# One fused operation, sums of squares by TensorE and spread cosine tiles at the last attention tile of a graph network kernel

### What is the reference?

```python
for b in range(BLOCKS):
    ...
    score = jnp.tanh(jnp.einsum('hnd,hmd->hnm', q, k))
    att = jnp.einsum('hnm,hmd->hnd', score, v)
    att = att.transpose(1, 0, 2).reshape(N, H)
    x = x + jax.nn.relu(att @ ffn_w[b].T + ffn_b[b])
fenzi = x @ x.T
fl = jnp.sqrt(jnp.sum(x * x + 1e-06, axis=1, keepdims=True))
cos_sim = jax.nn.softmax(fenzi / (fl @ fl.T), axis=-1)
top_v, top_i = jax.lax.top_k(cos_sim, TOPK)
cw = jax.nn.softmax(top_v, axis=-1)
neighbor_sess = jnp.sum(cw[..., None] * x[top_i], axis=1)
```

### What was edited?

For the last tile of the second block, VectorE prepares -bias and y + bias, and one operation computes max(ps, -bias) + (y + bias), which equals relu(ps + bias) + y. The squares are taken from that column tile, and TensorE multiplies them by a column of ones into bank 5. The copy to rows is done by ScalarE. Of the first block's cosines one tile stands before the turn to rows, three between the sums and the turn to columns, one after it, and the last tile after `unit_lo`; before it was two, then three, then the turn, then the last.

```diff
+        ones = sb("ones", 1)
+        minus_bias = sb("minus_bias", 1)
...
+            pool.memset(ones[:, :], 1.0).then_inc(consts_set, 1)
...
-            pool.wait_ge(consts_set, 1)
+            pool.wait_ge(consts_set, 2)
...
-            relu_of(1, TILES - 1, last_f)
+            def y_rows_of(job):
+                act.wait_ge(side_ready, job + 1)
+                copy(y_rows[:, N - TW:N], bank(7)).then_inc(side_done, 1)
...
-                    if u == TILES - 1:
+                    if u == 1:
+                        y_rows_of(last_f + 1)
+                    if u == TILES - 2:
                         unit_hi_of(TILES - 1, last_f + 2)
...
-            cosines(0, range(2))
+            pe.wait_ge(consts_set, 2)
+            cosines(0, range(1))
             y_to_rows(last_f + 1)
-            cosines(0, range(2, TILES - 1))
+            pe.wait_ge(y_squared, 3 * (TILES - 1) + 1)
+            for q in range(BPT):
+                mm = pe.matmul(bank(TILES - 1)[:, q:q + 1], exp_stage[:, q * P:(q + 1) * P], ones[:, :],
+                               start=True, stop=True)
+            mm.then_inc(sums_ready, 1)
+            cosines(0, range(1, TILES - 2))
             unit_to_columns(TILES - 1, last_f + 2)
+            cosines(0, [TILES - 2])
             pe.wait_ge(side_done, last_side)
             cosines(0, [TILES - 1])
...
+            last_y, last_sums = plane_y[:, N - TW:N], squares[:, BLOCKS - BPT:BLOCKS]
+            dve.tensor_scalar(minus_bias[:, :], ffnb_s[:, 1:2], -1.0, None, ALU.mult).then_inc(biased, 1)
+            dve.tensor_scalar(last_y, last_y, ffnb_s[:, 1:2], None, ALU.add).then_inc(biased, 1)
             att_of(1, TILES - 1)
-            y_of(1, TILES - 1)
-            rows_of(TILES - 1, last_f + 1)
+            dve.wait_ge(biased, 2)
+            dve.wait_ge(side_ready, last_f + 1)
+            dve.scalar_tensor_tensor(out=y_stage[:, :], in0=bank(7), scalar=minus_bias[:, :], in1=last_y,
+                                     op0=ALU.max, op1=ALU.add).then_inc(side_done, 1)
+            dve.wait_ge(side_done, last_f + 1)
+            dve.tensor_tensor(out=exp_stage[:, :], in0=y_stage[:, :], in1=y_stage[:, :],
+                              op=ALU.mult).then_inc(y_squared, 1)
+            dve.wait_ge(sums_ready, 1)
+            dve.tensor_scalar(last_sums, bank(TILES - 1)[:, 0:BPT], P * 1e-6, None, ALU.add).then_inc(y_squared, 2)
+            dve.wait_ge(side_done, last_f + 2)
             unit_of(TILES - 1, last_f + 2)
```

More of the change, by code:

```diff
@@ L182, in gnn_kernel @@
         relu_kept, k_hi_kept, q_hi_kept = sem("relu_kept"), sem("k_hi_kept"), sem("q_hi_kept")
-        y_squared = sem("y_squared")
+        y_squared, sums_ready, biased = sem("y_squared"), sem("sums_ready"), sem("biased")
         y_out, x_again = sem("y_out"), sem("x_again")
```

### Where does the old version spend its time?

The page is one execution under the profiler, slowest core; times in us unless marked ns, Lnnn a source line. Parts: engine busy times, 40 slices in busy tenths (PEclk is TensorE's granted clock), DMA queues, the critical chain, the costliest instruction groups (busy, mean ns, idle before and its releaser), DMA issues.

```text
span 1290.6 us, 17629 instructions
## 1 busy us (share of the span) xinstructions
PE 1248.1 (97%) x6030; PEld 782.3 (61%) x6030; DVE 697.2 (54%) x801; ACT 820.7 (64%) x945; POOL 171.1 (13%) x194
## 2 busy tenths in 40 slices
PE   9999999999999999999998599998999999999995
PEld 8677744444444445444446355554787878888774
DVE  4787600000000001110117999985889889888996
ACT  4676655556555555555656777772777777777773
POOL 0211000000000000000002444466200000000332
PEclk9999999999999999999998899999999999999998
DMA  7988400000000000000005255558688899999893
GB/s 245 340 290 283 151 1 1 1 1 1 1 1 20 31 1 9 9 9 1 9 9 179 74 153 143 155 155 274 205 280 301 311 317 332 335 321 328 308 316 113
DMA packets 66167, 193.93 MB, mean 150 GB/s; under 512 B 7424, under 2 KB 11264, under 8 KB 65984
## 3 DMA queue, kind: packets, MB, share of 16 engines
q1 hardware_dynamic: 62112, 184.51, 41.5%
q0 software_dynamic: 2704, 6.03, 1.7%
q10 hardware_dynamic: 1296, 2.62, 0.6%
HBM read 189.99 MB, written 3.15 MB: 150 GB/s over the span
## 4 chain that ended last, share of the span: by engine, by line
PE 84%; DVE 9%; issue 2%; DMA 2%; ACT 1%; POOL 1%; POOLq 0%; DVEq 0%; SPq 0%; ACTq 0%
PE ps L941 20%; PE ps L934 17%; PE ps L796 9%; PE ps L794 9%; PE ps L795 9%; PE ps L804 3%; DVE top_v L1441 3%; DVE top_i L1445 2%; PE ps L1075 2%; PE ps L1077 1%; PE ps L1076 1%; PE ps L821 1%; DMA raw_front<-in_adj_t 1%; PE ps L950 1%; PE ps L814 1%
## 5 line engine op out<-in xcount | busy, mean ns | idle before, releaser
L612 ACT ACTIVATE probs<-ps 128x1024 f32<-128x1024 f32 x288 | 271.5, 1032 | 149.7 <-PE ps L934 149.7
L1186 DVE TENSOR_TENSOR lo_cheb<-raw_cheb,hi_cheb 128x1024 fp32r<-128x1024 f32 x216 | 262.0, 1238 | 39.8 <-ACT hi_cheb L504 35.6
L504 ACT ACTIVATE hi_cheb<-raw_cheb 128x1024 fp32r<-128x1024 f32 x216 | 226.3, 1058 | 72.3 <-PE ps L796 57.8
L941 PE MATMUL ps<-probs,v_rows 128*64 128x512 f32 x1152 | 262.8, 598 | 0.0
L941 PEld LDWEIGHTS ps<-probs,v_rows 128*64 128x64 f32 x1152 | 76.3, 136 | 149.3 <-issue 124.3
L934 PE MATMUL ps<-q_hi,k_hi 64*128 64x512 f32 x576 | 122.7, 421 | 0.0
L794 PE MATMUL ps<-hi_cheb,a_hi 128*128 128x512 f32 x288 | 118.4, 411 | 0.4 <-DVE lo_cheb L1186 0.3
L934 PE MATMUL ps<-q_hi,k_lo 64*128 64x512 f32 x576 | 113.9, 389 | 0.0
L934 PE MATMUL ps<-q_lo,k_hi 64*128 64x512 f32 x576 | 113.6, 389 | 0.0
L796 PE MATMUL ps<-hi_cheb,a_lo 128*128 128x512 f32 x288 | 112.7, 391 | 0.0
L795 PE MATMUL ps<-lo_cheb,a_hi 128*128 128x512 f32 x288 | 112.4, 390 | 0.0
(11 more groups left out here) (166 smaller groups left out, 1826.3 us busy)
## 6 DMA issues: line engine op xcount, KB each, us to landing
raw_cheb<-in_adj_t SPq DMA_DIRECT2D x264, 512.0 KB, 5.0
raw_front<-in_adj_t SPq DMA_DIRECT2D x72, 512.0 KB, 4.9
adj_kept<-in_adj_t SPq DMA_DIRECT2D x6, 512.0 KB, 9.8
x_rows_s<-in_x_rows SPq DMA_DIRECT2D x6, 256.0 KB, 4.0
plane_x<-in_x_cols SPq DMA_DIRECT2D x6, 256.0 KB, 5.8
plane_x<-in_x_rows ACTq DMA_DIRECT2D x1, 1536.0 KB, 6.4
y_scratch<-y_rows SPq DMA_DIRECT2D x6, 256.0 KB, 2.3
out_rows<-out_stage POOLq DMA_DIRECT2D x5, 256.0 KB, 4.4
```

What stands on the lines that cost most here:

```text
L504: return act.activation(dst, src, ACT.Copy)
L612: act.activation(probs[g % PROBS], ps[:, HEADS * s * TW:HEADS * (s + 1) * TW], ACT.Tanh).then_inc(tanh_done, 1)
L941: mm = pe.matmul(bank(6)[h * DH:(h + 1) * DH, :], v_rows[b][:, g * P + h * DH:g * P + (h + 1) * DH], probs[g % PROBS][:, h * TW:(h + 1) * TW],
L1186: return dve.tensor_tensor(out=dst, in0=a, in1=b.bitcast(F32), op=ALU.subtract)
```

### How fast was the old version?

| | |
|---|---|
| time, median of three runs | 1292.4 us (1290.54 to 1292.47) |
| profiled execution | 1292.26 us, span 1290.6 us |
| mean granted TensorE clock | 0.987 |
| PE busy | 1248.1 us (97%) |
| DVE (VectorE) busy | 697.2 us (54%) |
| ACT (ScalarE) busy | 820.7 us (64%) |
| POOL (GpSimd) busy | 171.1 us (13%) |

### What happened to the run time?

Change in run time: -0.21%.

| | before | after |
|---|---|---|
| median of 22 runs | 1292.61 us | 1289.31 us |
| lowest, highest | 1289.78, 1294.54 us | 1287.21, 1293.73 us |
| profiled execution | 1292.26 us, span 1290.6 us | 1291.30 us, span 1289.6 us |

The ratio after to before is 0.9979, 95% interval 0.9973 to 0.9986: the kernel became 2.7 us faster, 1.8 to 3.5 us. The two medians lie 3.3 us apart, within that.

The account below looks back on a forecast made before the run. The prediction took one serial hand-over between engines as the bound: 2.2 us from pieces, plus 1.2 us if the clock stays full, 3.4 us in all; it took 3.1 us, giving 1289.3 us, range 1287.0 to 1291.3 us.

Parts of the forecast that it names:

- That what changes in this chain reaches the end whole: Last attention product to first row search: time saved in this serial hand-over between engines should reach the end whole.
- The pieces were said to have only 0.02 to 0.04 us between them: Hand-over after the last attention product: engines follow each other with only 0.02 to 0.04 us between pieces.
- The pieces taken away, predicted 2.2 us: Hand-over: relu, row copy and row reduction removed, 0.72 us each; sums added 0.7 us, overlapped squaring returned 0.7 us: 2.2 us.
- the sums, taken as no longer than the turn of the same blocks: Four products with a column of ones, added to the hand-over: bound 0.66 us, with hand-over 0.7 us.
- The fused operation saved 0.59 us and not 0.72 us: Hand-over: removing the ScalarE relu was to save 0.72 us with its hand-over.
- The clock, predicted 1.2 us: Full TensorE clock was to save 0.46 us at the last turn and about 0.7 us at the last tile's products.
- The reason given for it: Three cosine tiles between sums and last turn last about as long as GpSimd's root, so TensorE hardly idles.
- The way to the slower side, a later clock fall: Later TensorE-bound stage: some 6 us at half speed costs 3 us more than saved, 1295.4 us; slower given 0.06.

### Why was the prediction right, and where its terms were off?

**The main cause.** The kernel became 2.7 us faster (ratio 0.9979, 0.9973 to 0.9986) because the serial hand-over from the last attention product to the first row search became 2.64 us shorter, 13.23 us to 10.59 us. By pieces of the two traces:

| piece | before us | after us | saved us |
|---|---|---|---|
| end of feed-forward product to end of `y_stage` | 1.45 | 0.86 | 0.59 |
| to the end of the sums of squares | 3.09 | 2.11 | 0.98 |
| GpSimd's root, then scaling the rows | 1.92 | 2.00 | -0.08 |
| last turn, with hand-over | 1.18 | 0.71 | 0.47 |
| last tile's three products, with hand-over | 1.71 | 1.01 | 0.70 |

The other pieces differ by 0.02 us at most. So in these two traces 1.49 us come from fewer and overlapped pieces and 1.17 us from the clock.

**That what changes in this chain reaches the end whole: right for what was added to it.** With the products with the column of ones issued nine times, the chain was 10.25 us longer than before's and the time 11.8 us longer (10.0 to 13.7 us). In all nine traces (before, after and the seven variants) the first product of the next stage that TensorE had to wait for started 44.09 or 44.10 us after the first search, whatever the chain's length. The pieces were said to have only 0.02 to 0.04 us between them; already in the old kernel 0.18 us passed between the sums and GpSimd's root (685.78 to 685.96 us), and in the new one 0.19 us.

**The pieces taken away, predicted 2.2 us: right in kind, too large.** Measured 1.49 us. The term that was mis-sized most is the sums, taken as no longer than the turn of the same blocks, 0.66 us, with 0.7 us including the hand-over: they took 1.07 us. The fused operation saved 0.59 us and not 0.72 us: it took 0.76 us against 0.70 us of the plain addition, and 0.07 us more passed before it in VectorE's queue. The same 0.07 us or so passed before the operation that reads the sums and before the scaling of the rows.

**The clock, predicted 1.2 us and counted at three parts in four: right in the trace, 1.17 us; its part of the time is not shown by itself.** With the three tiles between the sums and the last turn cut to 8 columns (most of their cosines are left out), so that TensorE idled 1.31 us there, the turn took 1.13 us and the last tile's first product 0.79 us at a mean granted clock of 0.79 from 678 to 694 us, and the chain grew from 10.59 to 11.73 us; the ratio to before was 0.9997 (0.9987 to 1.0007). With the kernel before's idle 2.30 us filled by three more tiles, the chain shrank from 13.23 to 12.08 us, but the ratio was 1.0006 (0.9996 to 1.0016). The same page of the Trainium skill, section "HAM oscillation — how this bites in real kernels", describes a kernel in which waits for DMA of about 3 to 5 us let TensorE's clock fall to half, and in which an order of the loop that avoids them pays. The idle times here were shorter, 1.31 and 2.30 us, and the clock fell all the same; avoiding them gave 1.14 and 1.15 us in the traces.

The mean granted clock of the executions of each kernel shows that the clock's rise is no accident of one trace:

| kernel | runs | mean granted clock | ratio of times |
|---|---|---|---|
| before | 54 | 0.986 | 1 |
| before, with the fused operation alone | 10 | 0.986 | 1.0007 |
| before, tiles in the new order | 10 | 0.986 | 1.0002 |
| after, TensorE idle before the turn | 12 | 0.986 | 0.9997 |
| before, idle time filled | 10 | 0.988 | 1.0006 |
| after without the fused operation | 12 | 0.988 | 0.9992 |
| after, tiles in the old order | 10 | 0.988 | 0.9980 |
| after | 22 | 0.988 | 0.9979 |

It also shows that a higher clock was not enough: with the idle time filled it was as high as in after, without a gain.

**The reason given for it: right about the wait, wrong that the new order of the tiles brings it.** The prediction said that in the new order three cosine tiles stand between the sums and the last turn, about as long as GpSimd's root takes. In after they do: they start at 685.08 us behind the sums, and TensorE goes from them into the turn. But with the old order put back into the new kernel, two tiles ahead of the turn to rows and three behind the sums, the chain was 10.59 us again and the ratio to before 0.9980 (0.9970 to 0.9989). With the new order alone in the old kernel TensorE still idled 2.25 us before the turn, and the ratio was 1.0002 (0.9992 to 1.0012). What places the tiles is that TensorE computes the sums itself. Before, the three tiles started at 683.14 us, while VectorE still copied, squared and summed, and were over long before the root. From the end of the turn to rows to the start of the last turn it took 4.35 us before and 3.44 us after; this stretch is 0.91 us shorter and holds 1.05 us of TensorE's own sums, which together take up 1.96 of the 2.30 us of idle time. The new order brought nothing that a run shows.

**The way to the slower side, a later clock fall: real, and not the outcome.** The first eight products of the next stage took 5.37 us in six of the nine traces and 3.67 us in the others, before and after among them. So it costs 1.7 us where it was seen, not the 3 us above the saving that were feared, and it was seen in variants of the old kernel and of the new one (see the last section).

**How the number came out.** The predicted 3.1 us weighted 3.4 us and 2.2 us. The parts measured are 1.49 + 1.17 = 2.66 us, less 0.02 us of the other pieces. That the forecast of 1289.3 us met the median of 1289.31 us is luck: the pieces were 0.7 us too large, the base of 1292.4 us was 0.2 us under the later median, and the interval of the gain is 1.8 to 3.5 us.

**What stays open.** One trace shows one execution, and the clock fell at different places: in the trace of before ahead of the last turn, in two variants of it (with the fused operation, and with the tiles in the new order) only behind the turn, 0.45 us cheaper, though TensorE idled 2.25 and 2.26 us there, against 2.30 us; without the fused operation it fell among the tiles ahead of the turn, with no idle time above 0.81 us. So neither where the clock falls nor what part it has in the gain is settled. Filling the idle time in the kernel before shortened the traced chain by 1.15 us, yet its time didn't fall; but its profiled execution, 1290.81 us, was the fastest of its ten, and their median was 1293.3 us. The fused operation alone took 0.32 us from the traced chain, since TensorE's second cosine tile held up the turn to rows, and gave no gain (1.0007, 0.9997 to 1.0016). Without the fused operation but with the rest of the change the ratio was 0.9992 (0.9982 to 1.0002). With TensorE idle before the last turn the time went back to the old kernel's, but that trace holds the later clock fall of 1.7 us besides the 1.14 us. No single part shows a gain clear of noise; the fused operation and the sums with the row copy do together, 0.9980 in the old order of the tiles. The later clock fall could hide a gain of this size; that it did was only argued.

### What carries over to other kernels?

In a serial hand-over count each piece with its start cost: moving one to an engine that works beside the others pays its full length, and a product with a column of ones costs its weight loads, not its columns (0.97 of 1.07 us here). Work that is to keep TensorE's clock up must fit into the wait: in the new kernel without the fused operation the clock fell all the same, and the three cosine tiles ahead of the turn, now at half clock, held it up by 1.0 us. Before crediting one part, look at what released the next piece: the fused operation was over 0.59 us sooner, but with a cosine tile still running on TensorE the chain got 0.32 us of it. Where a part is worth about 1 us and a later clock fall costs 1.7 us, ask several traces and many runs, not one of each.

### What did the runs show of the hardware that was not expected?

**A clock that recovers early can fall again.** Some 35 us after the first search TensorE, idle for 4.2 to 5.4 us, restarts at half clock with 18 cosine products, then waits for the rows that GpSimd normalises (`plane_x`, 3.1 us), then runs the next stage's first eight products. These started at the same time after the first search in all traces, but took either 3.67 us (mean granted clock 1.00 in after) or 5.37 us (0.68 in the same kernel in the old order). The sooner the clock had come back, the sooner the cosines ended and the longer TensorE idled:

| kernel | idle before us | eight products us |
|---|---|---|
| before | 2.46 | 3.67 |
| after | 2.62 | 3.67 |
| before, idle time filled | 2.69 | 3.67 |
| before, with the fused operation alone | 2.87 | 5.37 |
| after, sums issued nine times | 2.90 | 5.37 |
| after, TensorE idle before the turn | 2.93 | 5.37 |
| after, tiles in the old order | 3.04 | 5.37 |
| after without the fused operation | 3.04 | 5.37 |
| before, tiles in the new order | 3.05 | 5.37 |

The chains of waits of the kernel after and of the same kernel in the old order, where "issue" is the idle time:

```profile
732.71 2.62 issue
735.33 3.67 PE ps L811 x8
```

```profile
730.98 3.04 issue
734.02 5.37 PE ps L811 x8
```

The nine traces fall into two groups without an exception. That the longer idle time is the cause was not tested, and its length alone isn't a rule: ahead of the last turn the clock fell after 1.31 us in one trace. The loss stayed: the last gather's transfer started 193.73 to 193.93 us after the first search in the three traces with 3.67 us, and 195.41 to 195.74 us after it in the six with 5.37 us.

**The clock fell during back-to-back products of one column.** The nine sets of sums, 72 matmul records, took 12.00 us, and the tiles behind them ran at half clock (0.43 us a product, against 0.23 us), though the profile calls TensorE busy in that stretch (14.91 of 16 us, granted clock 0.79):

```profile
678.00:694.00 16.00, 14.91 (x85) 12.25 (x82) 2.13 (x3) 1.20 (x2) 0.00 (x0) 0.79 0.00 1
```
